# Gating moved ahead of the down products, experts 1 to 7 summed in PSUM, residual added in channel layout, and the engines' orders written anew

## The chip, the cores and the metric

One Trainium2 chip, eight NeuronCores. Every core runs the same program on its own share of the rows, and no core talks to another. The metric is the device time in microseconds of the slowest core.

## The reference, cut to what matters

Four samples pass through four blocks; all arithmetic is fp32.

```
h = concat(tok(x), txt(ids))            # 512 image rows and 77 text rows, 128 channels
h = h + linear_attention(layernorm(h))
h = h + ffn(layernorm(h))               # attention, then a dense mixture of 8 experts:
    y    = attention_output @ Wo
    gate = softmax(y @ gate_W + gate_b)             # one weight per row and expert
    hid  = gelu(einsum("bnd,edf->bnef", y, W1) + b1)
    eo   = einsum("bnef,efd->bned", hid, W2) + b2
    out  = einsum("bned,bne->bnd", eo, gate)        # sum over the experts
```

`tok` is four eight-channel attentions over 512 rows with a mix, `txt` is a transformer of four layers over 77 rows. The experts multiply (128 x 512) and (512 x 128) weights; the down product is linear in `hid`, so a row's gate may stand before or after it.

## The kernel before, in words

**Sharing.** Two cores share a sample. Each computes the token and linear attention for all 512 image rows (4 tiles of 128) and the whole text tower, and from the last attention's queries on only its own rows: 4 x 64 image rows and 39 text rows, 295 columns (`NROWS`), padded to 296 (`NALL`), held as channels x rows.

**Engines and orders.** There is no scheduler. Each engine runs a list of steps in strict order, and semaphores tie the engines together. Three lists exist: `image_steps`, `text_steps`, `expert_steps`. `run` builds an engine's order by merging the text list into the image list at places written out by hand (`TEXT_AFTER`: for each text step of that engine, the number of image steps ahead of it), and then appends the expert steps. `KEEP_WARM` names steps of TensorE ahead of which it issues so many extra bf16 products of 256 columns on a zero tile (`keep_warm`); they compute nothing. 18 more stand ahead of `project`; the table holds 148.

**Front.** `scores(u)` makes a score tile, VectorE takes its row maximum; after eight, `max_rows(0)` turns the maxima and VectorE adds them into `q2T` (L1334), which releases `turned(0)`. `turned(u)` makes transposed scores, ScalarE takes the exp, `values(u)` multiplies. Then come the linear attention (`lin_*`, `x_*` for text rows) and the last attention: `f_*` for the image rows, four query tiles n = 0..3, and `x_f_*` for the text rows. A text layer is `t_turn1` to `t_down`; its softmax is `t_shift_a/b` (L1542, L1544). Every fp32 matrix product shows as two instructions.

**Experts.** `up(e)` makes 4 products into four PSUM banks, ScalarE applies GELU into `hid` (L1182), `spread(e)` broadcasts expert e's gate over the channels (PSUM bank 4 or 5), ScalarE copies it to `gate_b`, `down(e)` makes 4 products into bank 2 or 3. VectorE (`gate_out`, L1501) forms `(down + b2) * gate` and L1504 adds it to `acc`. TensorE's order is up(e+1), spread(e+1), down(e), with down(6), down(7) last. `finish` turns `acc` back to rows by five transposes, VectorE adds the residual `seq` (L1510) and `seq_t` (L1512), and SP stores both (L431, L433).

**Normalising** (L1361) is one VectorE `tensor_scalar` with two pointer scalars, and `f_turn`, `f_query` and `x_f_turn` scale on VectorE (L1412, L1420, L1627).

Of the kernel before, what the change touches and what calls it, by code (L numbers as in the profile page):

```python
# [13 lines left out]
F32 = mybir.dt.float32  # L14
# [58 lines left out]
def image_steps():  # L73
# [40 lines left out]
    main.insert(main.index(("f_turn_keys", 1)) + 1, ("gate_weights", 0))  # L114
    return main
# [12 lines left out]
def expert_steps():  # L128

    steps = [("gate", 0), ("y", 0), ("gate_split", 0), ("up", 0), ("up", 1), ("gate_turn", 0)]  # L130
    for e in range(E):
        if e >= 1 and e + 1 < E:
            steps += [("up", e + 1), ("spread", e + 1)]
        steps.append(("down", e))
        if e == 0:
            steps += [("spread", 0), ("spread", 1)]
        steps.append(("gate_out", e))
# [1627 lines left out]
```

## Time and profile before

| | us |
|---|---|
| median of 3 runs (180.53 to 202.73) | 181.16 |
| the profiled execution, its time | 181.22 |
| its span, slowest core (core 4) | 179.4 |
| spans of the eight cores | 177.3 to 179.4 |
| TensorE busy | 164.8 |
| VectorE busy | 94.0 |
| ScalarE busy | 75.5 |
| GpSimd busy | 33.4 |

One execution was profiled, and the rows of the slowest core are read. The span runs from the first to the last instruction; 1.8 us of the execution's time lie outside it. "Idle before" is idle time of the engine ahead of an instruction, with what ended it. TensorE's time contains the extra products, which are no work.

### The profile page before, as it was taken

Reading aid. Unit: us, or ns where it says so; the run is one execution under the profiler, and the core shown is the slowest. Engines: PE = TensorE matmul, PEld = TensorE weight load, DVE = VectorE, ACT = ScalarE, POOL = GpSimd, SP = SyncE. Lnnn points to the kernel's source line nnn. Section 1 sums busy time; section 2 is a strip of 40 time slices with the busy share of each in tenths; the row PEclk is TensorE's granted clock in tenths of the full one; section 3 lists DMA queues with packets and bytes.
Section 4 is the critical chain, followed back from the end, with each engine's and each line's share of the span. In section 5 each row is a group of like instructions: output and inputs, shape, how many; then the busy total and the mean of one; then the engine's idle time right before and its main releaser. Section 6 shows DMA issues by size and latency. Waiting matters only on the chain.

```text
span 179.4 us, 3124 instructions; the slowest of 8 cores (177.3 to 179.4 us)
## 1 busy us (share of the span) xinstructions
PE 164.8 (92%) x1161; PEld 122.8 (68%) x1161; DVE 94.0 (52%) x253; ACT 75.5 (42%) x162; POOL 33.4 (19%) x72
## 2 busy tenths in 40 slices
PE   7898899999999989799989898899989999999971
PEld 5366588889898546375777885675757677777751
DVE  3178963676803866068675666685662412222242
ACT  2152327633376652722203603142463855555500
POOL 6034011200432141040034134513200000000000
PEclk9999999999999999999999999999999999999998
DMA  6759999994000000000000000000000000000001
GB/s 84 161 128 207 283 285 275 262 329 160 4 2 0 0 0 4 0 2 0 5 0 4 0 0 0 0 4 0 2 0 4 0 0 0 4 0 2 0 0 34
DMA packets 5227, 10.06 MB, mean 56 GB/s; under 512 B 1155, under 2 KB 1988, under 8 KB 5212
## 3 DMA queue, kind: packets, MB, share of 16 engines
q1 hardware_dynamic: 4948, 9.78, 20.4%
q8 instruction: 9, 0.15, 0.4%
q10 hardware_dynamic: 232, 0.04, 0.2%
q14 instruction: 6, 0.05, 0.1%
q0 software_dynamic: 32, 0.04, 0.1%
HBM read 9.71 MB, written 0.15 MB: 55 GB/s over the span
## 4 chain that ended last, share of the span: by engine, by line
PE 63%; issue 16%; DVE 9%; POOL 4%; DMA 3%; ACT 2%; DVEq 1%; POOLq 1%; SPq 0%
PE ps L568 58%; PE ps L565 5%; DMA xT<-in_xT 3%; POOL tx_rs L468 1%; POOLq L489 1%; DVE tkbd L1530 1%; POOL xf L490 1%; DVE xl L1361 1%; DVE nmax L1329 1%; POOL lqbd L483 1%; DVE fp L1457 0%; ACT fp L1157 0%; POOL xfr L468 0%; DVE tx_n L1361 0%; DVE tok_o L1347 0%
## 5 line engine op out<-in xcount | busy, mean ns | idle before, releaser
L568 PE MATMUL ps<-warm 128*128 128x252 bf16 (+2 forms) x138 | 25.7, 313 | 1.3 <-POOL warm L439 1.3
L1182 ACT ACTIVATE hid<-ps,cols 128x296 f32<-128x296 f32 x32 | 15.8, 506 | 9.1 <-PE ps L568 9.1
L568 PEld LDWEIGHTS ps<-warm 128*128 128x128 bf16 x138 | 13.8, 107 | 7.1 <-issue 2.3
L568 PE MATMUL ps<-y_all,w 128*128 128x296 f32 x64 | 17.2, 414 | 0.2 <-DVE y_all L1466 0.2
L568 PE MATMUL ps<-hid,w 128*128 128x296 f32 x64 | 17.1, 412 | 0.0
L568 PE MATMUL ps<-v_tok,probT 128*128 128x65 f32 x128 | 16.2, 270 | 0.2 <-ACT probT L1108 0.2
L568 PEld LDWEIGHTS ps<-v_tok,probT 128*128 128x128 f32 x128 | 15.8, 191 | 0.7 <-ACT probT L1108 0.5
L568 PEld LDWEIGHTS ps<-y_all,w 128*128 128x128 f32 x64 | 12.0, 190 | 4.2 <-DVE y_all L1466 0.6
L1108 ACT ACTIVATE probT<-ps 128x512 f32<-128x512 f32 x16 | 9.4, 593 | 13.0 <-PE ps L568 12.9
L568 PEld LDWEIGHTS ps<-hid,w 128*128 128x128 f32 x64 | 11.8, 190 | 3.3
L1501 DVE SCALAR_TENSOR_TENSOR gated<-ps,cols,gate_b 128x296 f32<-128x296 f32 x7 | 3.7, 526 | 19.4 <-PE ps L568 19.4
L1085 ACT ACT_TABLE_LOAD x9 | 11.5, 1283 | 0.2
L1329 DVE TENSOR_REDUCE nmax<-ps 128x1 f32<-128x512 f32 x16 | 10.7, 683 | 0.6 <-PE ps L568 0.5
L568 PEld LDWEIGHTS ps<-thT,txt_w 128*128 128x128 f32 x48 | 6.0, 191 | 3.9 <-ACT thT L1193 1.7
L568 PEld LDWEIGHTS ps<-lv,la 128*128 128x128 f32 x64 | 8.2, 191 | 0.8 <-DVE la L1380 0.4
L568 PE MATMUL ps<-lv,la 128*128 128x65 f32 x64 | 8.0, 271 | 0.2 <-DVE la L1380 0.2
L1566 DVE TENSOR_TENSOR tx<-ps,tx_res 77x128 f32<-77x128 f32 x8 | 2.3, 286 | 10.5 <-PE ps L568 10.5
L568 PE MATMUL ps<-q2T,kbd 128*128 128x256 f32 x32 | 7.7, 321 | 0.0
L568 PE MATMUL ps<-thT,txt_w 128*128 128x77 f32 x48 | 7.0, 283 | 0.4 <-ACT thT L1193 0.4
L1380 DVE TENSOR_TENSOR la<-ps,cst 128x1024 f32<-128x1024 f32 x4 | 4.9, 1218 | 4.3 <-PE ps L568 4.1
L568 PE MATMUL ps<-kbd,qT 128*128 128x512 f32 x16 | 6.7, 439 | 0.1
L1221 ACT ACTIVATE thT<-ps,cols 128x77 f32<-128x77 f32 x4 | 1.7, 416 | 11.1 <-PE ps L565 11.0
(289 smaller groups left out, 315.5 us busy)
## 6 DMA issues: line engine op xcount, KB each, us to landing
w<-in_w SPq DMA_DIRECT2D x16, 256.0 KB, 12.6
txt_w<-in_txt_w SPq DMA_DIRECT2D x3, 768.0 KB, 14.5
lin_w<-in_lin_w SPq DMA_DIRECT2D x1, 640.0 KB, 13.2
txt_w<-in_txt_w SPq DMA_DIRECT2D x1, 512.0 KB, 5.1
rows<-in_rows SPq DMA_DIRECT2D x1, 308.0 KB
ffn_w<-in_ffn_w SPq DMA_DIRECT2D x1, 260.0 KB, 12.9
tok_w<-in_tok_w SPq DMA_DIRECT2D x2, 128.0 KB, 3.5
xT<-in_xT SPq DMA_DIRECT2D x1, 256.0 KB, 4.6
```

Source lines behind the costliest of these rows:

```text
L468: return pool.tensor_tensor(dst, src, neghalf[0:rows_, 0:n], ALU.pow)
L483: pool.tensor_tensor(lqbd[:, i % 2, :, :], lq[:, i * P:(i + 1) * P].unsqueeze(1).broadcast_to([P, LH // 2, P]), part_col("hquad", 4).unsqu ...
L489: pool.drain()
L565: return pe.transpose(dst, src, cst[0:rows_in, CONST["ident"]:CONST["ident"] + rows_in])
L568: return pe.matmul(dst, lhsT, rhs, start=start, stop=stop, skip_group_check=True)
L1085: act.activation(unused[:, k:k + 1], nothing[:, :], function)
L1108: act.activation(probT[:, u % 3, :, :, :], ps[:, 2 + u % 2, :].rearrange("p (k t l) -> p k t l", k=2, t=2), ACT.Exp, scale=DQ ** -0.5).the ...
L1182: act.activation(hid[:, e % 2, f, :], ps[:, (0, 1, TA, TB)[f], 0:NALL], ACT.Gelu_apprx_tanh, bias=col("eb", e * EK + f)).then_inc(S["gelu" ...
L1329: dve.tensor_reduce(nmax[:, i, c:c + 1], ps[:, u % 2, :], AX.X, ALU.max, negate=True).then_inc(S["max_done"], 1)
L1380: dve.tensor_tensor(la[:, i % 2, :, :], ps[:, 0:2, :].rearrange("p g (h t) -> p (g h) t", h=LH // 2), const("c01", P).unsqueeze(1).broadca ...
L1501: dve.scalar_tensor_tensor(dst, ps[:, 2 + e % 2, 0:NALL], col("b2", e), gate_b[:, e % 2, :], ALU.add, ALU.mult).then_inc(S["acc_used"], 1)
L1566: dve.tensor_tensor(tx[:, :], ps[0:TXT, bank, 0:D], tx_res[:, :], ALU.add).then_inc(S["t_sum"], 1)
```

## The change

1. Expert 0 goes as before, but into bank 3 alone. For experts 1 to 7 a new VectorE step `gate_hidden(e)` multiplies each of the four `hid` tiles by the gate in PSUM (128 x 296), and `down(e)` adds its products onto bank 2 without clearing it, one sum over seven experts. `gate_out(e)` now only adds `b2 * gate` to `acc` and waits for no down product. Seven of the eight `gate_b` copies of ScalarE go; the second half of `gated` goes.
2. The residual is turned to channels: new step `turn_rows` (5 transposes on TensorE after `f_turn_probs(0)`, a 295-column copy on ScalarE), added once to `acc` in `gate_out(0)`. `y` now waits for that copy.
3. `finish`: VectorE adds bank 2 to `acc` in two parts (128 and 168 columns), each part is turned as soon as it is there, VectorE and ScalarE copy one result each, and three transfers of 64, 64 and 19.5 KB store the output instead of two of 128 and 19.5 KB. The host puts the rows back in place.
4. `f_turn`, the query scaling of `f_query` and `x_f_turn` move to ScalarE. Normalising becomes a `scalar_tensor_tensor` whose second operand is the rate broadcast along the row.
5. Some waits swap places within a step. `TEXT_AFTER` and `KEEP_WARM` are new: the table holds 120 in place of 148. The text bias of `t_up` stays as it is.

```diff
@@ image_steps, expert_steps
+    main.insert(main.index(("f_turn_probs", 0)) + 1, ("turn_rows", 0))
...
+        if e >= 1:
+            steps.append(("gate_hidden", e))
         steps.append(("down", e))
@@ KEEP_WARM
-    ('scores', 2): 11, ('scores', 3): 1, ('scores', 4): 12, ('t_turn1', 0): 2, ('t_project', 0): 1,
-    ('t_turn_a', 0): 5, ('t_turn_b', 0): 8, ('values', 0): 1, ('turned', 2): 4, ('t_turn2', 0): 1,
-    ('t_values', 1): 1, ('values', 8): 5, ('t_down', 1): 6, ('lin_keys', 0): 2, ('t_turn2', 2): 13, ('t_down', 2): 2, ('t_turn1', 3): 2, ('lin_state', 0): 2, ('t_turn_a', 3): 3, ('lin_scores', 2): 1, ('lin_turn_out', 3): 3, ('x_scores', 0): 2, ('x_project_out', 0): 9, ('f_lengths', 0): 6, ('f_turn_keys', 1): 3,
-    ('x_f_turn', 0): 2, ('x_f_kv', 0): 1, ('x_f_lengths', 0): 17, ('x_f_turn_keys', 0): 5, ('x_f_scores', 0): 4, ('f_turn_probs', 2): 5, ('x_f_turn_probs', 0): 2, ('f_turn_probs', 3): 2, ('gate', 0): 1, ('up', 0): 3
+    ('scores', 2): 14, ('scores', 3): 3, ('scores', 4): 10, ('scores', 5): 1, ('t_turn1', 0): 1, ('scores', 6): 1, ('max_rows', 0): 1, ('t_scores', 0): 4, ('scores', 10): 1, ('values', 2): 2, ('turned', 5): 1,
+    ('values', 8): 1, ('turned', 11): 2, ('t_turn_b', 1): 2, ('lin_turn', 0): 1, ('lin_scores', 0): 1,
+    ('t_out', 2): 2, ('t_up', 2): 1, ('lin_turn_out', 3): 8, ('f_turn', 0): 4, ('x_turn', 0): 5, ('f_kv', 0): 4, ('f_lengths', 0): 7, ('gate_weights', 0): 5, ('x_project_out', 0): 2, ('f_turn_probs', 0): 6,
+    ('x_f_kv', 0): 5, ('f_turn_probs', 1): 3, ('x_f_lengths', 0): 1, ('x_f_turn_keys', 0): 3, ('x_f_scores', 0): 2, ('f_values', 3): 2, ('x_f_turn_probs', 0): 4, ('x_f_values', 0): 4, ('up', 0): 6
@@ TEXT_AFTER, vector (the other three lists are new in the same way)
-    "vector": (5, 7, 9, 9, 10, 11, 12, 14, 15, 17, 22, 22, 24, 26, 27, 29, 35, 36, 36, 37, 39, 39, 39, 40, 40, 40, 41,
-        41, 43, 44, 44, 47, 48, 48, 48, 52, 52, 53, 55, 56, 59, 62, 64, 64, 66, 67, 67, 69, 71),
+    "vector": (6, 10, 11, 11, 12, 13, 16, 16, 20, 20, 27, 32, 33, 33, 33, 35, 35, 35, 36, 37, 39, 39, 40, 40, 41, 41,
+        44, 44, 46, 48, 48, 51, 52, 52, 52, 55, 55, 56, 57, 59, 62, 65, 65, 67, 67, 67, 70, 70),
@@ sync
-            sp.dma_start(out_img, seq[0:OWN, :, :]).then_inc(S["stored"], 16)
+            sp.dma_start(out_img[:, 0, :], out_rows[:, 0, :]).then_inc(S["stored"], 16)
+            sp.wait_ge(S["fin_copied"], 1)
+            sp.dma_start(out_img[:, 1, :], out_rows[:, 1, :]).then_inc(S["stored"], 16)
@@ tensor
+            def turn_rows(_):
+                pe.wait_ge(*x_at("dve", "f_moments"))
+                pe.wait_ge(S["rq_done"], 1)
+                pe.wait_ge(S["resid"], TT)
+                for i in range(TT):
+                    transpose(ps[:, 5, i * OWN:i * OWN + P], seq[:, i, :])
+                transpose(ps[:, 5, NOWN:NOWN + TXT], seq_t[:, :], TXT).then_inc(S["res_full"], 1)
@@ down
-                if e >= 2:
-                    pe.wait_ge(S["acc_used"], e - 1)
-                out = ps[:, 2 + e % 2, 0:NALL]
+                out = ps[:, 3 if e == 0 else 2, 0:NALL]
                 for f in range(EK):
-                    pe.wait_ge(S["gelu"], EK * e + f + 1)
-                    mm = product(out, w2[:, e * EK + f, :], hid[:, e % 2, f, :], start=(f == 0), stop=(f == EK - 1))
+                    if e == 0:
+                        pe.wait_ge(S["gelu"], f + 1)
+                    else:
+                        pe.wait_ge(S["hid_gated"], EK * (e - 1) + f + 1)
+                    mm = product(out, w2[:, e * EK + f, :], hid[:, e % 2, f, :], start=(e <= 1 and f == 0), stop=(e in (0, E - 1) and f == EK - 1))
@@ finish, tensor
-                for i in range(TT):
-                    mm = transpose(ps[0:OWN, 4, i * P:(i + 1) * P], acc[:, i * OWN:(i + 1) * OWN])
...
+                for k in range(2):
+                    pe.wait_ge(S["acc_done"], k + 1)
+                    transpose(ps[:, k, 0:D], acc[:, k * P:(k + 1) * P]).then_inc(S["fin_full"], 1)
+                transpose(ps[0:OWNT, TA, 0:D], acc[:, NOWN:NOWN + OWNT]).then_inc(S["fin_full"], 1)
@@ scalar
+            def f_turn(k):
+                act.wait_ge(S["ft_full"], k + 1)
+                half = slice(k * TOK // 2, (k + 1) * TOK // 2)
+                act.activation(fT[:, half], ps[:, 5, half], ACT.Identity, scale=col("fg"), bias=col("fc")).then_inc(S["ft_done"], 1)
@@ vector
-            def normalise(dst, x, mean, rate):
-                return dve.tensor_scalar(dst, x, mean, rate, ALU.subtract, ALU.mult)
+            def normalise(dst, x, mean, rate, n=P):
+                return dve.scalar_tensor_tensor(dst, x, mean, rate.broadcast_to([n, D]), ALU.subtract, ALU.mult)
...
+            def gate_hidden(e):
+                dve.wait_ge(S["gs_full"], e + 1)
+                for f in range(EK):
+                    dve.wait_ge(S["gelu"], EK * e + f + 1)
+                    dve.tensor_tensor(hid[:, e % 2, f, :], ps[:, 4 + e % 2, 0:NALL], hid[:, e % 2, f, :], ALU.mult).then_inc(S["hid_gated"], 1)
...
+                if e == 0:
+                    dve.wait_ge(S["down_full"], 1)
+                    dve.wait_ge(S["gs_done"], 1)
+                    dve.scalar_tensor_tensor(acc[:, :], ps[:, 3, 0:NALL], col("b2", 0), gate_b[:, :], ALU.add, ALU.mult)
                     dve.drain()
+                    dve.wait_ge(S["res_done"], 1)
+                    dve.tensor_tensor(acc[:, 0:NROWS], acc[:, 0:NROWS], resT[:, :], ALU.add)
+                else:
+                    dve.scalar_tensor_tensor(acc[:, :], ps[:, 4 + e % 2, 0:NALL], col("b2", e), acc[:, :], ALU.mult, ALU.add).then_inc(S["gs_used"], 1)
+                dve.drain()
 
             def finish(_):
+                dve.wait_ge(S["down_full"], E)
+                for part in (slice(0, P), slice(P, NALL)):
+                    dve.tensor_tensor(acc[:, part], ps[:, 2, part], acc[:, part], ALU.add).then_inc(S["acc_done"], 1)
                 dve.wait_ge(S["fin_full"], 1)
+                dve.tensor_copy(out_rows[:, 0, :], ps[:, 0, 0:D]).then_inc(S["fin_done"], 1)
+                dve.wait_ge(S["fin_full"], 3)
+                dve.tensor_copy(out_t[:, :], ps[0:OWNT, TA, 0:D]).then_inc(S["fin_done"], 1)
```

Under the new lists VectorE's steps at the start run scores 7, t_project 0, max_rows 0, t_shift_a 0, t_shift_b 0 (before: t_shift_a 0, t_shift_b 0, scores 7, t_turn_b 0, max_rows 0), and at the end of the front f_scores 3, f_turn_probs 2, f_turn_probs 3, x_f_scores 0 (before: x_f_scores 0, f_scores 3, f_turn_probs 2, x_f_turn_probs 0, f_turn_probs 3). On TensorE t_down 0 has moved from place 27 of the order to 35, and x_f_scores 0 from 144 to 148.

## Rows read from the trace of the kernel before

**Rows 1.** The page: busy time by engine, and the chain that ended last.

```profile
PE 164.8 (92%) x1161; PEld 122.8 (68%) x1161; DVE 94.0 (52%) x253; ACT 75.5 (42%) x162; POOL 33.4 (19%) x72
PE 63%; issue 16%; DVE 9%; POOL 4%; DMA 3%; ACT 2%; DVEq 1%; POOLq 1%; SPq 0%
```

**Rows 2.** Busy time by stretch: window and length, each engine (instructions), granted clock, DMA.

```profile
24.30:60.00 35.70, 35.50 (x300) 30.55 (x294) 19.88 (x56) 19.77 (x38) 6.69 (x15) 1.00 0.48 150
60.00:80.00 20.00, 17.69 (x123) 11.15 (x122) 10.98 (x31) 9.48 (x20) 5.81 (x8) 1.00 0.01 1
...
140.30:174.00 33.70, 33.59 (x139) 25.52 (x139) 7.89 (x21) 19.28 (x42) 0.00 (x0) 1.00 0.00 1
```

**Rows 3.** The extra products alone, by stretch: same columns as rows 2.

```profile
60.00:80.00 20.00, 2.14 (x9) 0.93 (x9) 0.00 (x0) 1.00 0.01 1
```

**Rows 4.** Timeline, last attention: start, length, engine, instruction (17 extra products in a row).

```profile
125.78 2.03 PE L568 MATMUL ps<-warm 128*128 128x256 bf16 x17
```

**Rows 5.** Timeline, VectorE: the text softmax and the end of the maxima.

```profile
19.73 0.47 DVE L1542 TENSOR_REDUCE tnm<-ps 77x4 f32<-77x308 f32 x1
...
23.58 0.41 DVE L1334 TENSOR_TENSOR q2T<-ps,qT 128x256 fp32r<-128x256 f32 x1
```

**Rows 6.** Timeline, end of the front: text softmax, last image tile, last copy.

```profile
131.95 0.77 DVE L1654 TENSOR_REDUCE xnm<-ps 78x1 f32<-78x589 f32 x1 [0.82 <-PE ps L568]
...
135.24 0.29 DVE L1457 TENSOR_SCALAR fp<-fp,fsum 128x128 f32<-128x128 f32 x1
...
137.99 0.20 ACT L1078 ACTIVATE foT<-ps 128x39 f32<-128x39 f32 x1 [1.17 <-PE ps L568]
```

**Rows 7.** Timeline, experts: the start (147 to 150 us) and one later expert.

```profile
147.57 0.53 DVE L1501 SCALAR_TENSOR_TENSOR acc<-ps,cols,gate_b 128x296 f32<-128x296 f32 x1 [2.19 <-ACT gate_b L1078]
...
149.12 2.15 PE L568 MATMUL ps<-hid,w 128*128 128x296 f32 x8
...
151.12 2.16 PE L568 MATMUL ps<-y_all,w 128*128 128x296 f32 x8
151.39 0.53 DVE L1501 SCALAR_TENSOR_TENSOR gated<-ps,cols,gate_b 128x296 f32<-128x296 f32 x1 [3.29 <-PE ps L568]
...
155.24 2.16 PE L568 MATMUL ps<-y_all,w 128*128 128x296 f32 x8
```

**Rows 8.** Timeline, the tail from the last down product to the last store.

```profile
174.00 0.53 DVE L1501 SCALAR_TENSOR_TENSOR gated<-ps,cols,gate_b 128x296 f32<-128x296 f32 x1 [0.91 <-PE ps L568]
...
175.14 0.74 PE L565 MATMUL ps<-cst,acc 128*64 128x128 f32 x5 [1.25 <-DVE acc L1504]
...
176.51 0.53 SPq L431 DMA_DIRECT2D out_img<-seq  x1
177.09 0.55 SPq L433 DMA_DIRECT2D out_txt<-seq_t  x1
```

**Rows 9.** VectorE's groups by shape: busy time, mean ns of one, idle before.

```profile
L1544 DVE TENSOR_TENSOR ts<-ps,tnm 77x308 f32<-77x308 f32 x8 | 3.8, 475 | 0.6
L1566 DVE TENSOR_TENSOR tx<-ps,tx_res 77x128 f32<-77x128 f32 x8 | 2.3, 286 | 10.5 <-PE ps L568 10.5
L1412 DVE TENSOR_SCALAR fT<-ps,cols 128x256 f32<-128x256 f32 x2 | 1.1, 544 | 0.7 <-PE ps L565 0.7
L1372 DVE SCALAR_TENSOR_TENSOR lk<-lmin,ps 128x256 f32<-128x256 f32 x2 | 0.8, 408 | 0.0
```

**Rows 10.** One line's instructions, L1361: count, ns shortest/median/longest, starts, form.

```profile
L1361 DVE TENSOR_SCALAR xl<-seq,mv,rs x4: 333/338/1068, 48.3 to 62.7; 128x128 f32<-128x128 f32 x4
```

**Rows 11.** ScalarE's groups by shape, same columns as rows 9.

```profile
L1193 ACT ACTIVATE thT<-ps,cols 128x77 f32<-128x77 f32 x4 | 1.7, 415 | 6.7 <-PE ps L565 6.7
L1078 ACT ACTIVATE fkT<-ps 128x256 f32<-128x256 f32 x2 | 0.8, 383 | 2.3 <-PE ps L565 2.3
L1078 ACT ACTIVATE sT_t<-ps 128x77 f32<-128x77 f32 x1 | 0.2, 236 | 4.6 <-PE ps L565 4.6
```

**Rows 12.** Span and mean granted TensorE clock of one other core.

```profile
core 2: 178.3 us, clock 0.982
```

More of the change, by code:

```diff
@@ L1066, in _ @@
                      lin_turn_out=lin_turn_out, lin_project=lin_project, f_turn=f_turn, f_kv=f_kv, f_query=f_query, f_lengths=f_lengths,
-                     f_turn_keys=f_turn_keys, f_scores=f_scores, f_turn_probs=f_turn_probs, f_values=f_values, y=y, gate=gate,
+                     turn_rows=turn_rows, f_turn_keys=f_turn_keys, f_scores=f_scores, f_turn_probs=f_turn_probs, f_values=f_values, y=y, gate=gate,
                      gate_turn=gate_turn, spread=spread, up=up, down=down, finish=finish, t_turn1=t_turn1, t_project=t_project,
@@ L1138, in f_query @@
             def f_query(_):
-                act.wait_ge(S["q_bd"], 1)
+                act.wait_ge(S["q_full"], 1)
                 act.wait_ge(S["zeroed"], 2)
+                for h in range(FH):
+                    part = slice(h * FD, (h + 1) * FD)
+                    op = act.activation(fqbd[part, :, h * OWN:(h + 1) * OWN], ps[part, 3, 0:NOWN].rearrange("p (t c) -> p t c", t=TT),
+                                        ACT.Identity, scale=qkg[part, :])
+                op.then_inc(S["q_bd"], 1)
                 for h in range(FH):
@@ L1145, in f_query, with turn_rows @@
                 copy(woT[:, :], ps[:, 3, NOWN:NOWN + P]).then_inc(S["wo_done"], 1)
+            def turn_rows(_):
+                act.wait_ge(S["res_full"], 1)
+                copy(resT[:, :], ps[:, 5, 0:NROWS]).then_inc(S["res_done"], 1)
             def f_turn_keys(k):
@@ L1244, in x_turn_out, with x_f_turn @@
                 copy(xoT[:, :, :], ps[:, TA, 0:4 * TXT].rearrange("p (g t) -> p g t", g=4)).then_inc(S["x_act"], 1)
+            def x_f_turn(_):
+                act.wait_ge(*x_at("pe", "turned_features"))
+                act.activation(fT_t[:, :], ps[:, TA, 0:TXT], ACT.Identity, scale=col("fg"), bias=col("fc")).then_inc(S["x_act"], 1)
             def x_f_kv(_):
@@ L1277, in _ @@
             run("scalar", dict(gate_weights=gate_weights, project=project, turned=turned, lin_turn=lin_turn, lin_keys=lin_keys, lin_values=lin_values, lin_turn_keys=lin_turn_keys,
-                     lin_turn_out=lin_turn_out, f_kv=f_kv, f_query=f_query, f_turn_keys=f_turn_keys, f_scores=f_scores,
-                     f_turn_probs=f_turn_probs, gate=gate, up=up, spread=spread, t_turn1=t_turn1, t_project=t_project,
+                     lin_turn_out=lin_turn_out, f_turn=f_turn, f_kv=f_kv, f_query=f_query, turn_rows=turn_rows, f_turn_keys=f_turn_keys, f_scores=f_scores,
+                     f_turn_probs=f_turn_probs, gate=gate, up=up, spread=spread, finish=finish, t_turn1=t_turn1, t_project=t_project,
                      t_shift_a=t_shift_a, t_shift_b=t_shift_b, t_turn_a=t_turn_a, t_turn2=t_turn2, t_up=t_up, x_turn=x_turn,
-                     x_project=x_project, x_values=x_values, x_turn_out=x_turn_out, x_f_kv=x_f_kv, x_f_lengths=x_f_lengths, x_f_turn_keys=x_f_turn_keys,
+                     x_project=x_project, x_values=x_values, x_turn_out=x_turn_out, x_f_turn=x_f_turn, x_f_kv=x_f_kv, x_f_lengths=x_f_lengths, x_f_turn_keys=x_f_turn_keys,
                      x_f_scores=x_f_scores, x_f_turn_probs=x_f_turn_probs, x_f_values=x_f_values))
@@ L1497, in gate_out @@
-                dve.wait_ge(S["down_full"], e + 1)
                 if e == 0:
+                    dve.wait_ge(S["down_full"], 1)
+                    dve.wait_ge(S["gs_done"], 1)
+                    dve.scalar_tensor_tensor(acc[:, :], ps[:, 3, 0:NALL], col("b2", 0), gate_b[:, :], ALU.add, ALU.mult)
                     dve.drain()
-                dst = acc[:, :] if e == 0 else gated[:, e % 2, :]
-                dve.scalar_tensor_tensor(dst, ps[:, 2 + e % 2, 0:NALL], col("b2", e), gate_b[:, e % 2, :], ALU.add, ALU.mult).then_inc(S["acc_used"], 1)
+                    dve.wait_ge(S["res_done"], 1)
```

108 lines of the change are left out of this document (43 added, 65 removed).

## The prediction

> **What bounds the kernel now.** I read the page first, then busy time by stretch, then the timeline of the stretches that the change touches, and last the groups by shape for prices. The page shows TensorE busy for 164.8 of 179.4 us, and the chain that ended last lies on TensorE for 63%, with 16% "issue" [rows 1]. VectorE is busy about half the time, so taking work off it is worth something only where TensorE waits for it. By stretch the kernel falls into two parts [rows 2]. The experts, 140.3 to 174.0 us, keep TensorE busy for 33.59 of 33.7 us: what VectorE and ScalarE do there is covered. The front, up to 140.3 us, has a packed middle (35.50 of 35.7 us from 24.3 on), but a loose stretch at 60 to 80 us: 17.69 us busy, of which 2.14 us are extra products [rows 2, 3]. So the slack of the front is its idle time plus its extra products, and the new orders aim there, while the new expert arithmetic can save only what lies at the stage's two ends.
>
> **Experts, the steady part.** One expert costs TensorE 155.24 - 151.12 = 4.12 us [rows 7]. The change removes and adds no product here; the eight gate products stay. VectorE now has four multiplications with one input in PSUM and one in SBUF. The same kind on 308 columns takes 0.475 us and on 128 columns 0.286 us, that is 1.05 ns per column [rows 9], so 0.46 us for 296. With the addition of `b2 * gate`, 0.53 us like L1501 [rows 7], VectorE has 4 x 0.46 + 0.53 = 2.4 us of work in 4.12 us. The gate of expert e+1 is in PSUM before `down(e)` starts, so the multiplications run beside `down(e)` and `up(e+2)`, about 4 us of cover for 1.9 us of work. Cost 0. Were that cover gone, `down` would start up to 1.9 us late per expert. ScalarE loses seven copies that lay under TensorE too: gain 0. The new order of waits on `spread` (for `gate_out` of two experts back) asks for something finished more than an expert earlier: 0.
>
> **Experts, the start.** Here the cover is thin. `gate_out(0)` starts at 147.57 us, and `down(1)` started at 149.12 us [rows 7]. Ahead of the first multiplication VectorE has 0.53 us for that and about 0.47 us for adding the residual (0.46 by the slope above), with gaps until 148.7 us; the first gated tile is there at 149.2 us, the others each 0.5 us later, and `down(1)` uses one each 0.5 us. It starts 0.1 us late and ends 0.2 us late: **+0.2 us**, bounds 0 and 1.9 (all four multiplications exposed). Queued behind it on TensorE is everything else of the experts, so this delay stays.
>
> **The tail.** The last down product ends at 174.0 us. Before, L1501 and L1504, five transposes (0.74 us), an addition and the store of the image rows at 176.51 us followed, and the last issue ended at 177.09 + 0.55 = 177.64 us [rows 8]. Now: the first 128 columns are added in 0.29 us [rows 9], done at 174.3; one transpose, at most 0.3 us, 174.65; a copy of 128 columns, again 0.29, 175.0; the first store is issued at about 175.1 us. The second part (0.33 us for 168 columns) and its copy on ScalarE run beside that. SP then issues three stores of 0.54 us each [rows 8]: the last ends at 176.7 us. The text store comes last as before. 177.64 - 176.7 = 0.94: **-1.0 us** with the smaller image transfer ahead of it. Bounds: -1.4 (the first store's own lead, 176.51 - 175.1) and -0.4 (one more issue of 0.54 us given back in full).
>
> **The residual.** `turn_rows` adds five transposes in the last attention, 0.74 us by the five of `finish` [rows 8], of which some 0.6 us is TensorE's own time; **+0.6 us** in the front unless it stands in a wait. It waits for the text rows' moments, and behind it on TensorE stand `f_scores(2)` and `x_f_turn`. The wait is for an addition (0.286 us, rows 9) and three shorter instructions, so up to 1.2 us where VectorE is late; beside it six extra products are placed, and I take 0. `y` waits for the copy of 295 columns, made many steps earlier: 0.
>
> **Steps moved to ScalarE, and normalising.** `f_turn` takes VectorE 0.544 us [rows 9]. ScalarE copies the same 256 columns in 0.383 us, and a scale and a bias from columns add 0.415 - 0.236 = 0.18 us [rows 11], so 0.56 us: no gain on the path. The query's two scalings and `x_f_turn` are alike, each within 0.1 us. VectorE is rid of 2.5 us in a stretch where it isn't the bound; I count 0, bounds -0.5 and +0.5. Normalising 128 columns takes 0.338 us [rows 10]. A `scalar_tensor_tensor` of 256 columns takes 0.408 us [rows 9], so 0.27 for 128, and a pointer scalar adds 0.08 (0.53 at 296 columns in rows 7 against 0.45 by the slope): 0.35 us. 0 again.
> One of the normalisings took 1.068 us in place of 0.338 [rows 10]: it stood 0.73 us while GpSimd worked. The Trainium skill (SBUF — State Buffer, "Who interferes with whom") says that a VectorE instruction with two SBUF inputs meets GpSimd's reads at the shared port as one in a two-port mode does; by it the new form keeps such stalls, and the sum stays; if the stall went, it would be 0.7 us less.
>
> **The orders.** This is the largest term and the least certain. The time of the front on TensorE is products + extra products + idle. The table of extra products falls from 148 to 120; six stand ahead of `up(0)` now and four stood there and at `gate`, so the front loses 144 - 114 = 30. Seventeen in a row took 2.03 us with the last one's latency of some 0.25 in it [rows 4], 0.11 us each: 3.3 us of TensorE's time less. If idle time stays as it was, the front gains 3.3; if each removed product leaves idle time behind, 0. A second count gives a reason for a gain: at the start VectorE now makes all eight maxima and `q2T` ahead of the text softmax. That softmax starts at 19.73 us and `q2T` came at 23.58 us [rows 5]; between stood two reductions, two additions and a copy of 0.47 us each, 2.35 us. The packed middle can start that much earlier, and the text layer, later by as much, runs under it. 3.3 and 2.35 less the 0.6 of the residual are 2.7 and 1.75; I take the middle, **-2.1 us** for the front with the residual in it. Bounds: +0.6, and -4.5 (half of the 2.3 us that TensorE idles from 60 to 80 us comes on top of 3.3).
>
> **Sum.** 179.4 - 2.1 + 0.2 - 1.0 = 176.5 us of span. 1.8 us lie outside the span in this execution, whose 181.22 us are the median's 181.16. **Forecast 178.3 us**, 1.6% less.
>
> **The rivals.**
> *The orders give more.* The stretch at 60 to 80 us is tightened too: 179.4 - 4.5 + 0.2 - 1.0 + 1.8 = 175.9 us. For it: idle and extra products together are 4.4 of 20 us there [rows 2, 3]. Against: from `lin_turn(0)` to the linear attention's second tile the lists are nearly the same as before, and text layer 2 is a chain of small steps there. Chance 0.20.
> *The orders give nothing.* Extra products turn into idle time and only tail and residual count: 179.4 + 0.6 + 0.2 - 1.0 + 1.8 = 181.0 us. For it: both orders are fitted, and the middle was packed before. Chance 0.17.
> *Slower: the text rows' softmax ends the front alone.* VectorE now does `x_f_scores` after the last image tile's `f_turn_probs`, no longer ahead of it. Its chain ran from 131.95 to 138.19 us, 6.2 us [rows 6]. VectorE was done with the last image tile at 135.5 us; started there, the chain ends at 141.7, 3.5 us later than now, if the image tiles are no earlier. 181.0 + 3.5 = 184.5 us. It makes the kernel slower than before from the point where the image tiles are less than 3.3 us earlier than now (3.5 + 0.6 + 0.2 - 1.0). Against: the text chain's matrix step stands only four places later, and ten extra products (1.1 us) after it bound the wait that the order itself expects. Chance 0.10, half of it above 184.8 because such a wait would also come in `turn_rows`.
> *Normalising costs twice.* The new form reads two fp32 tensors from SBUF. At one more ns per column, 15 times 128 columns, nearly all on the text chain, are 2.0 us: 180.3 us. Against: no row shows such a form of that size; `scalar_tensor_tensor` with PSUM runs at 1 ns per column. The Trainium skill (Vector Engine (DVE) Microarchitecture Reference, "Points that are easy to get wrong") says that this form with two SBUF sources that aren't bf16 has half the throughput. Chance 0.05.
> *The clock.* With 30 extra products fewer TensorE may fall from 2.4 to 1.2 GHz in a loose stretch. Core 2's mean clock of 0.982 [rows 12] is 0.018 x 2 x 178 = 6.4 us at the low level, and its span is at most 1.0 us above the shortest. As much again here: 179.3 us. All stretches that I read have 1.00 [rows 2]. Chance 0.05.
>
> **How the numbers follow.** The forecast has 0.43, its own range 176.8 to 179.8 us. For all cases 175.6 to 181.8 us leaves out the lower part of the first rival and the slower one, about 0.17 together. Two per cent, about what a measurement of this kernel can tell from no change, is 177.5 and 184.8 us. Faster: 0.20 from the first rival and a quarter of the forecast's 0.43, 0.30 together. Slower: 0.05 from the text chain and 0.02 for what I don't see. The rest, 0.63, is within.
>
> **What would show it.** Right: `q2T` near 21.3 us, `up(0)` near 138.2 us, TensorE without a gap from there to the end of `down(7)` but for some 0.2 us at `down(1)`, first store about 1.1 us after the last down product, and eight steady experts of 4.12 us. Wrong: `down(e)` waiting for L1504's successor in each expert; L1361 at 0.4 us or more; TensorE idle ahead of `x_f_values` by over 1 us; a clock below 1.00 before 174 us; `up(0)` at 140 us with the extra products' time found again as idle time between 24 and 80 us.

## The result, and the profile after

The changed kernel takes 183.58 us (median of 5 runs, 182.37 to 184.34), the kernel before 181.2 us beside it: ratio 1.0144, 95% interval 1.0075 to 1.0214. The forecast was 178.3 us. Ratios here and below are of undisturbed executions (in some, the cores of one whole die run at a lower clock, whatever the kernel; three of these five are left), medians and counts of cores are of all executions unless it is said otherwise, and a "whole core" is one whose mean granted clock is at least 0.996.

The first view is span and clock by core, of the changed kernel:

```profile
core 1: 176.0 us, clock 0.999
...
core 4: 180.5 us, clock 0.969
```

Two things happened at once. Core 1 went from 178.2 to 176.0 us, and the median span of all whole cores from 177.6 to 176.4 us: there the change is a gain. But core 4, at 180.5 us, lies 4.1 us above that median, with a lower mean clock, and the slowest core is the time. In the five runs 10 of 40 cores have a mean clock under 0.975, at least one in each run; of the kernel before it was 1 of 192 in the next comparison. The same stretches on core 4 (window and length, each engine with instructions, granted clock, DMA):

```profile
43.00:46.00 3.00, 2.33 (x34) 1.61 (x34) 1.18 (x3) 1.63 (x4) 1.67 (x5) 1.00 0.00 0
46.00:49.00 3.00, 3.00 (x29) 2.89 (x25) 1.40 (x4) 0.00 (x0) 0.00 (x0) 0.60 0.02 5
49.00:52.00 3.00, 3.00 (x17) 3.00 (x15) 1.26 (x5) 0.78 (x2) 1.00 (x2) 0.50 0.01 3
...
55.00:58.00 3.00, 3.00 (x22) 3.00 (x21) 0.00 (x0) 1.75 (x4) 0.00 (x0) 0.69 0.00 0
```

TensorE goes to its lower level, 1.2 GHz, at about 46.5 us and is back at 2.4 GHz ten microseconds later, and that in the packed middle, where it is the bound. What it did before it fell (timeline, TensorE, core 4):

```profile
43.39 0.50 PE L572 MATMUL ps<-cst,ts 77*77 77x77 f32 x4
43.72 0.38 PE L575 MATMUL ps<-warm 128*128 128x512 bf16 x1
44.74 0.50 PE L572 MATMUL ps<-cst,ts 77*77 77x77 f32 x4 [0.64 <-ACT ts L1238]
45.17 0.46 PE L575 MATMUL ps<-tpT,tv 77*32 77x77 f32 x8
...
46.47 1.88 PE L575 MATMUL ps<-v_tok,probT 128*128 128x65 f32 x8
48.88 0.77 PE L575 MATMUL ps<-q2T,kbd 128*128 128x256 f32 x2
```

It idles 0.64 us ahead of `t_turn_b(1)`, for the second half of a text softmax. Behind it come 1.7 us (44.74 to 46.47 us) of narrow work, `t_turn_b(1)` and the text products of `t_values(1)`. "Narrow" here is what the lines show as 77\*77 or 77\*32; "wide" is 128\*128, as in the extra products and the image products. The products that follow take 1.6 to 1.7 times as long as on a core that kept its clock. Core 1 is such a core. It has the same picture and the same 0.64 us idle:

```profile
44.37 0.50 PE L572 MATMUL ps<-cst,ts 77*77 77x77 f32 x4 [0.64 <-ACT ts L1238]
...
46.10 1.11 PE L575 MATMUL ps<-v_tok,probT 128*128 128x65 f32 x8
...
47.43 0.48 PE L575 MATMUL ps<-q2T,kbd 128*128 128x256 f32 x2
```

Now the front of core 1. The kernel before, core 1: first the extra products alone (the middle, and the sum from 24.3 to 138 us), then all work in the middle and from 24.3 to 138 us:

```profile
24.30:60.00 35.70, 3.33 (x14) 1.36 (x14) 0.00 (x0) 1.00 0.47 139
...
sum 113.70, PE 15.85 PEld 7.56 POOL 0.00; mean PE 3.17 PEld 1.51 POOL 0.00
...
24.30:60.00 35.70, 35.50 (x295) 30.55 (x295) 20.00 (x59) 19.43 (x39) 6.82 (x16) 1.00 0.47 139
...
24.30:138.00 113.70, 106.92 (x875) 81.74 (x875) 67.84 (x198) 47.94 (x106) 26.39 (x43) 1.00 0.15 45
```

The changed kernel, core 1, the same views:

```profile
24.30:60.00 35.70, 1.98 (x7) 0.70 (x7) 0.00 (x0) 1.00 0.42 129
...
sum 113.70, PE 13.11 PEld 5.51 POOL 0.00; mean PE 2.62 PEld 1.10 POOL 0.00
...
24.30:60.00 35.70, 33.98 (x277) 28.83 (x276) 19.22 (x59) 18.23 (x37) 7.18 (x16) 1.00 0.42 129
...
24.30:138.00 113.70, 104.77 (x848) 79.23 (x846) 66.20 (x194) 49.61 (x111) 26.41 (x43) 1.00 0.14 41
```

In the middle the extra products fell by 1.35 us (3.33 to 1.98) and idle time rose by 1.52 us (35.70 less busy: 0.20 to 1.72). From 24.3 to 138 us it is 2.74 us less of extra products, and idle time went from 6.8 to 8.9 us. Idle time grew by most of what was taken out, and one piece of it is the 0.64 us that core 4 shows.

The start did what the second count of the prediction said, and more. The kernel before, core 1 (timeline: first product, `q2T`, first product of the linear stage, `up(0)`), and then the changed kernel:

```profile
5.60 2.78 PE L568 MATMUL ps<-xT,tok_w 128*128 128x512 f32 x4 [0.34 <-DMA xT<-in_xT]
...
22.39 0.41 DVE L1334 TENSOR_TENSOR q2T<-ps,qT 128x256 fp32r<-128x256 f32 x1
...
57.05 0.60 PE L568 MATMUL ps<-sT,lin_w 128*128 128x256 f32 x2
...
139.10 2.76 PE L568 MATMUL ps<-y_all,w 128*128 128x296 f32 x10 [0.23 <-DVE y_all L1466]
```

```profile
5.06 1.90 PE L575 MATMUL ps<-xT,tok_w 128*128 128x512 f32 x4
...
17.75 0.41 DVE L1370 TENSOR_TENSOR q2T<-ps,qT 128x256 fp32r<-128x256 f32 x1
18.56 0.47 DVE L1575 TENSOR_REDUCE tnm<-ps 77x4 f32<-77x308 f32 x1 [0.39 <-PE ps L575]
...
56.54 0.59 PE L575 MATMUL ps<-sT,lin_w 128*128 128x256 f32 x2
```

Measured from the first product of a core, `q2T` came 16.8 us later before and 12.7 us later now. From `q2T` to the first product of the linear stage (`sT,lin_w`) it was 34.7 us and is 38.8 us: 4.1 us won, 4.1 us given back. That this is because the text layer only moved under the middle is my reading of the lists and not measured. From the core's first product to that place it is 51.45 before, 51.48 us now.

The experts, core 1: start and one steady period of 157.57 - 153.45 = 4.12 us (timeline):

```profile
138.23 1.01 PE L575 MATMUL ps<-y_all,w 128*128 128x296 f32 x3
...
146.10 0.47 DVE L1533 TENSOR_TENSOR acc<-acc,resT 128x295 f32<-128x295 f32 x1
146.71 1.58 DVE L1523 TENSOR_TENSOR hid<-ps,hid 128x296 f32<-128x296 f32 x4
147.23 2.01 PE L575 MATMUL ps<-hid,w 128*128 128x296 f32 x7
...
153.45 2.16 PE L575 MATMUL ps<-y_all,w 128*128 128x296 f32 x8
...
157.57 2.16 PE L575 MATMUL ps<-y_all,w 128*128 128x296 f32 x8
```

And the tail, the kernel before and then the changed one, both core 1:

```profile
171.77 0.91 PE L568 MATMUL ps<-hid,w 128*128 128x296 f32 x3
...
175.31 0.54 SPq L431 DMA_DIRECT2D out_img<-seq  x1
175.89 0.59 SPq L433 DMA_DIRECT2D out_txt<-seq_t  x1
```

```profile
172.14 0.53 DVE L1541 TENSOR_TENSOR acc<-ps,acc 128x128 f32<-128x128 f32 x2 [1.97 <-PE ps L575]
172.48 0.68 PE L572 MATMUL ps<-cst,acc 128*128 128x128 f32 x3 [0.39 <-DVE acc L1541]
...
173.17 0.35 SPq L436 DMA_DIRECT2D out_img<-out_rows  x1
173.56 0.43 SPq L438 DMA_DIRECT2D out_img<-out_rows  x1
174.04 0.45 SPq L440 DMA_DIRECT2D out_txt<-out_t  x1
```

The last down product of the changed kernel ends at 172.10 us. The first store comes 1.07 us later (before: 2.63 us), and the last issue ends 2.39 us later (before: 3.80 us).

### The profile page after: what moved, and what is told of

The parts are those of the page before. It is cut to its first block, busy times and chain, and to the rows that moved or that the text cites. A ratio compares the mean times of both kernels' runs of the same rounds, so it can differ in the third digit from the quotient of the medians.

```text
span 180.5 us, 3085 instructions; the slowest of 8 cores (175.5 to 180.5 us)
## 1 busy us (share of the span) xinstructions
PE 166.3 (92%) x1138; PEld 125.2 (69%) x1138; DVE 100.5 (56%) x272; ACT 76.2 (42%) x162; POOL 33.3 (18%) x72
## 4 chain that ended last, share of the span: by engine, by line
PE 68%; DVE 14%; issue 5%; POOL 3%; ACT 3%; DMA 3%; DVEq 2%; POOLq 1%; SPq 0%
PE ps L575 62%; PE ps L572 6%; DMA xT<-in_xT 3%; DVE nmax L1365 2%; DVE la L1416 1%; POOL tx_rs L475 1%; DVE tx_n L1397 1%; DVE tkbd L1563 1%; POOLq L496 1%; DVE tx L1599 1%; DVE xl L1397 1%; POOL rs_f L475 1%; DVEq L1340 1%; ACT fqbd L1163 1%; DVE st_f L1325 0%
## 5 line engine op out<-in xcount | busy, mean ns | idle before, releaser
L575 PE MATMUL ps<-warm 128*128 128x252 bf16 (+2 forms) x112 | 22.7, 321 | 1.3 <-POOL warm L446 1.3
L575 PE MATMUL ps<-v_tok,probT 128*128 128x65 f32 x128 | 18.9, 299 | 0.0
L575 PEld LDWEIGHTS ps<-v_tok,probT 128*128 128x128 f32 x128 | 18.4, 220 | 0.7 <-ACT probT L1123 0.3
L1523 DVE TENSOR_TENSOR hid<-ps,hid 128x296 f32<-128x296 f32 x28 | 11.1, 459 | 9.5 <-PE ps L575 9.2
L575 PEld LDWEIGHTS ps<-warm 128*128 128x128 bf16 x112 | 11.4, 109 | 6.7 <-issue 2.5
L575 PEld LDWEIGHTS ps<-thT,txt_w 128*128 128x128 f32 x48 | 7.3, 215 | 2.3 <-issue 1.6
L575 PE MATMUL ps<-q2T,kbd 128*128 128x256 f32 x32 | 8.7, 355 | 0.0
L1397 DVE SCALAR_TENSOR_TENSOR tx_n<-tx,tx_mv,tx_rs 77x128 f32<-77x128 f32 x9 | 3.9, 433 | 5.3 <-POOL tx_rs L475 5.3
L475 POOL TENSOR_TENSOR tx_rs<-tx_ve,neghalf 77x1 f32<-77x1 f32 x9 | 5.0, 550 | 9.3 <-DVE tx_ve L1329 9.3
```

What stands on the lines that cost most here:

```text
L475: return pool.tensor_tensor(dst, src, neghalf[0:rows_, 0:n], ALU.pow)
L575: return pe.matmul(dst, lhsT, rhs, start=start, stop=stop, skip_group_check=True)
L1397: return dve.scalar_tensor_tensor(dst, x, mean, rate.broadcast_to([n, D]), ALU.subtract, ALU.mult)
L1523: dve.tensor_tensor(hid[:, e % 2, f, :], ps[:, 4 + e % 2, 0:NALL], hid[:, e % 2, f, :], ALU.mult).then_inc(S["hid_gated"], 1)
```

## The experiments

Theory: the changed arithmetic gains what its tail says; the loss is the clock, and it falls because of the idle time ahead of `t_turn_b(1)`. Rivals: the orders themselves are worse; idle time alone does it anywhere; the new normalising form is at fault.

**Fill the idle time.**

```diff
-    ('values', 8): 1, ('turned', 11): 2, ('t_turn_b', 1): 2,
+    ('values', 8): 1, ('turned', 11): 2, ('t_turn_b', 1): 8,
```

> The changed kernel with six more extra products ahead of t_turn_b(1) (8 in place of 2), where TensorE stood idle for 0.64 us at 44 us and one core's clock then halved for some ten microseconds. Theory 'the clock': the idle time ahead of the packed middle is what lets the clock fall. Then the falls of about 10 us go from nearly all cores and executions, no core's mean clock is below 0.98, and the median falls from 183.6 to 178 to 179.5 us. Rival 'bad luck of cores': falls come anyway, whatever stands in the gap: median 183 to 184, mean clock of the slowest core 0.96 to 0.97. Either way an undisturbed core stays at 176.0 to 176.5 us, as six products of 0.11 us fit the 0.64 us.

180.98 us (12 runs, where at most 179.5 was expected), ratio to before 0.9959 (0.9925 to 0.9994); none of 96 cores under 0.975. TensorE is busy for 2.98 us of 43 to 46 us, and whole cores stand at 176.7 us. Six extra products of 0.12 us are worth 2.6 us of the kernel's time (183.58 less 180.98; 3.4 us by the undisturbed executions, whose median here is 180.22). Short falls of some 3 us (mean clock 0.975 to 0.993) stay on 20 of the 96 cores (73 of 192 of the kernel before beside it).

**The old orders with the new arithmetic.** `TEXT_AFTER` and `KEEP_WARM` of before (places counted anew where a step changed engine), all else as changed.

> All arithmetic of the changed kernel, with the orders and the extra products of the kernel before (turn_rows stays after f_turn_probs(0)). Theory: the new orders bring the 0.64 us gap and nothing for the front, and the new arithmetic brings 1.6 us at the tail, less 0.3 at the first gated expert, less up to 0.6 for turn_rows. Then undisturbed cores take 176.5 to 177.5 us, there are no falls of 10 us, and the median is 180 to 181, faster than the kernel before. Rival: the new arithmetic causes the loss (VectorE later, ScalarE's new steps on the path): 183 us or more, with the falls.

179.94 us (7 runs), ratio 0.9936 (0.9909 to 0.9963), none of 56 cores under 0.975, whole cores 176.3 us. So the arithmetic gains 0.6%, and the new orders turned that into a loss of 1.4%. On whole cores new orders (176.4) and old (176.3) are worth the same. This kernel keeps every change but the orders and has no long fall, so the arithmetic is not the cause.

**The same idle time in the kernel before.** There `values(8)` loses its five extra products.

```diff
-    ('t_values', 1): 1, ('values', 8): 5, ('t_down', 1): 6,
+    ('t_values', 1): 1, ('t_down', 1): 6,
```

> The kernel before without the five extra products ahead of values(8), which stand at the same place of the second text layer. Theory 'the clock': idle time of 0.5 to 0.7 us there, ahead of the packed middle, makes one core or more fall to half clock for about 10 us in most executions, and the kernel before becomes 183 to 185 us. Rival: the gap alone is harmless, the falls need the new arithmetic or orders: 181 us, clocks as before.

181.28 us (12 runs), ratio 0.9998 (0.9965 to 1.0031), none of 96 cores under 0.975, with this in its trace (timeline, core 1):

```profile
43.72 1.08 PE L568 MATMUL ps<-v_tok,probT 128*128 128x65 f32 x8 [0.71 <-ACT probT L1108]
```

Idle time of 0.71 us with wide image products behind it costs nothing. My theory needed more than idle time.

**The old normalising form in the changed kernel.**

```diff
-    return dve.scalar_tensor_tensor(dst, x, mean, rate.broadcast_to([n, D]), ALU.subtract, ALU.mult)
+    return dve.tensor_scalar(dst, x, mean, rate, ALU.subtract, ALU.mult)
```

> The changed kernel with normalising as one tensor_scalar with two pointer scalars again. L1397 took 0.433 us on average for the nine text normalisations against 0.363 before, so the text chain is up to 9 x 0.07 = 0.6 us shorter; the two long ones of xl (1.07 us before) tell whether the port stall differs. Theory: undisturbed cores 0 to 0.6 us shorter than 176.2, the falls stay, median 182.5 to 184. Rival: the form of this instruction is what made the kernel slower: 181 or less.

185.69 us (5 runs), ratio 1.0188 (1.0123 to 1.0253, from two undisturbed runs), 10 of 40 cores under 0.975: the falls stay without the new form. In the profiled run core 2 falls at the same place, between 46 and 57 us. The mean duration by groups is 421 ns for `tx_n` with the old form against 433 ns with the new one. The filled kernel (0 of 96) and this one (10 of 40) stood in one comparison on one chip.

**Move the step.** `t_turn_b(1)` and `t_values(1)` one image step later on TensorE, behind `values(10)`.

> The changed kernel with t_turn_b(1) and t_values(1) one image step later on TensorE, behind values(10), whose eight products then stand where TensorE idled for 0.64 us. Theory 'gap ahead of the text products': with work in the gap the falls of 10 us go, and the gap's time is won too: undisturbed cores 175.5 to 176.3 us, median 178.5 to 180.5. Rival: the extra products of the run before helped only because they are wide (128 x 256); the token products are 65 columns wide, so the falls stay and the median is 183 or more.

181.3 us (6 runs), ratio 0.9862 (0.9736 to 0.9989, from three undisturbed runs), none of their 24 cores under 0.975 (2 of 48 in all six), whole cores 176.4 us. 0.69 us of idle time stands later now, at 47 us: behind the narrow work and two wider products, and ahead of image products. The profiled run shows no fall there on any core.

**Build the picture into the kernel before.** Its `t_turn_b(1)` and `t_values(1)` earlier, behind image step 31 on TensorE (24 on VectorE), so that narrow products follow the idle time.

> The kernel before with t_turn_b(1) and t_values(1) two image steps earlier on TensorE (and the copy on VectorE with them), so that TensorE waits some 0.7 us for the second half of the text softmax and the narrow text products follow at once. Without extra products ahead of values(8) the same length of idle time, with the token products behind it, did nothing. Theory: idle time of 0.6 us or more right between the narrow transposes and the narrow text products is what the clock does not survive: falls of about 10 us on one core or more in most executions, 183 to 186 us. Rival: it is something else in the new orders: 181 to 182 us, no mean clock below 0.975.

183.6 us (12 runs), ratio 1.0061 (1.001 to 1.0112), whole cores at 179.6 us: slower by its order alone, with none of the 64 cores of undisturbed runs under 0.975. (In all twelve runs it is 8 of 96, cores 4 to 7 in two of them; of the kernel before beside it 28 of 232.) Its timeline, core 1:

```profile
39.47 0.50 PE L562 MATMUL ps<-cst,ts 77*77 77x77 f32 x4 [0.62 <-ACT ts L1203]
39.80 0.27 PE L565 MATMUL ps<-warm 128*128 128x252 bf16 x1
40.01 0.46 PE L565 MATMUL ps<-tpT,tv 77*32 77x77 f32 x8
```

So 0.62 us and the narrow run behind it were not enough in this place, and the expectation failed. What differs: one extra product more behind the transposes, 0.02 us less of idle time, and the work ahead. Which of them decides was not tried.

**What stands behind the idle time.** Six extra products behind `t_turn_b(1)`; the idle time stays.

```diff
-    ('t_turn_b', 1): 2, ('lin_turn', 0): 1,
+    ('t_turn_b', 1): 2, ('t_values', 1): 6, ('lin_turn', 0): 1,
```

> The changed kernel with six extra products right behind the narrow transposes that follow the idle 0.64 us, ahead of the narrow text products. The idle time itself stays. Theory (the idle time and the run of narrow text products behind it, together, bring TensorE's clock down): the falls to 1.2 GHz of about 10 us go, no core under 0.975, median near 180.8 us (176.4 of the undisturbed cores, 0.6 us for the extra products less what they hide of the wait for the copies, and the 3.6 us that lay between undisturbed span and time in the run that filled the idle time). Rival (what happened ahead of and in the idle time has already decided): falls stay, about 10 of 40 cores under 0.975, median near 184 us.

180.7 us (12 runs), ratio 0.9972 (0.9936 to 1.0009); none of 96 cores under 0.975. Timeline, core 1:

```profile
44.13 0.50 PE L572 MATMUL ps<-cst,ts 77*77 77x77 f32 x4 [0.64 <-ACT ts L1238]
44.47 0.81 PE L575 MATMUL ps<-warm 128*128 128x512 bf16 x3
45.21 0.46 PE L575 MATMUL ps<-tpT,tv 77*32 77x77 f32 x8
```

The same 0.64 us is harmless here with wide products behind it. Up to the end of the idle time both kernels are the same, so the idle time alone had not decided anything; in the changed kernel it takes the narrow run behind it as well.

**More idle time.** The three extra products ahead of it are taken out.

```diff
-    ('values', 8): 1, ('turned', 11): 2, ('t_turn_b', 1): 2, ('lin_turn', 0): 1,
+    ('turned', 11): 2, ('lin_turn', 0): 1,
```

> The changed kernel without the three extra products ahead of the idle time (one ahead of values 8, two ahead of the narrow transposes): idle time 0.64 us grows to about 0.95 us. Theory (idle time in this place sets how often the clock falls): more cores under 0.975 than the 10 of 40 of the changed kernel, near half of them, median 184 to 186 us; undisturbed cores the same 176.4 us, since nothing later moves. Rival (the length has no part, it is the order of the narrow products alone): share of about a quarter as before, median 183.6 us.

186.85 us (4 runs) against 180.8 us: three small products less cost 3 us more than in the changed kernel. (One of the four runs counts as undisturbed, so there is no ratio; it took 186.77 us.) 23 of 32 cores are under 0.975, at least five in each run, and whole cores stand at 176.5 us as before. Core 0 of the profiled run: its clock, its stretch from 58 to 60 us, and the idle time:

```profile
core 0: 181.7 us, clock 0.962
```

```profile
58.00:60.00 2.00, 2.00 (x11) 1.91 (x11) 0.41 (x2) 0.58 (x3) 0.13 (x1) 0.50 0.00 0
```

```profile
44.57 0.50 PE L572 MATMUL ps<-cst,ts 77*77 77x77 f32 x4 [0.86 <-ACT ts L1238]
```

0.86 us in place of 0.64 us takes the share from a quarter to nearly three quarters, and core 0 is still at half clock at 60 us; cores 4 and 6 are until about 66 us. All six fallen cores of the profiled run fall between 45.5 and 47.5 us. Filled, 0.64 and 0.86 us give 0 of 96, 10 of 40 and 23 of 32. This run and the one before it (0 of 96) stood in one comparison on one chip.

**What the inner gates are worth.** Old orders, gates on the experts' outputs as before; turned residual and split finish kept.

> Old orders, turned residual and split finish kept, but the gates applied to each expert's output as in the kernel before, with acc complete only after two more VectorE instructions. Separates the parts of the new arithmetic. Theory: the tail loses again the 0.53 us of the multiplication and its gap (store 1.65 us after the last down product, not 1.07), the start of the experts wins 0.28 back (33.6 us from the first up product to the last down product, not 33.87): undisturbed cores 176.6, median 180.2. Most of the 1.3 us gain is then the turned residual with the split finish, and not the inner gates. Rival: the PSUM sum carries the gain, and this kernel is as slow as the one before, 177.5 and 181.3 us.

180.49 us (12 runs), ratio 0.9913 (0.9863 to 0.9962), whole cores 176.8 us against 176.3 us with the inner gates. The ratio does not tell it from the inner gates' 0.9936; the places do. From `up(0)` to the last down product it takes 33.58 us against 33.87, from there to the first store 1.76 us against 1.07. So of the 1.56 us won in the tail, 0.87 are the turned residual and the split finish, and 0.69 the sum in PSUM, of which 0.29 is paid at the first gated expert. (These are single profiled executions.)

**The residual one expert later.** Old orders; the addition of `resT` moves from `gate_out(0)` to `gate_out(1)`.

```diff
-                    dve.wait_ge(S["res_done"], 1)
-                    dve.tensor_tensor(acc[:, 0:NROWS], acc[:, 0:NROWS], resT[:, :], ALU.add)
...
+                if e == 1:
+                    dve.drain()
+                    dve.wait_ge(S["res_done"], 1)
+                    dve.tensor_tensor(acc[:, 0:NROWS], acc[:, 0:NROWS], resT[:, :], ALU.add)
```

> Old orders and all new arithmetic, with the residual added after the first gated expert (in gate_out(1)) and not ahead of it. The residual's 0.47 us goes from the path of down(1): theory 33.6 us from the first up product to the last down product, not 33.87, undisturbed cores 176.0, median 179.6. Rival: down(1) waits for the gate in PSUM or the GELU, and nothing changes: 33.87, 179.9.

179.91 us (12 runs), ratio 0.9903 (0.986 to 0.9945), whole cores 176.0 us, `up(0)` to the last down product 33.58 us. The 0.29 us are back: it was the addition of `resT` ahead of the first gated tile that cost them. Cores 1, 5 and 6 show a short fall, this time in the loose stretch. Core 1, clock 0.987:

```profile
72.69 1.82 PE L571 MATMUL ps<-lqbd,lk 64*128 64x512 f32 x4 [0.88 <-ACT lktok L1089]
```

```profile
72.00:76.00 4.00, 3.31 (x11) 1.69 (x12) 1.23 (x1) 2.43 (x5) 1.04 (x1) 0.62 0.00 0
```

**Fill that one too.** The kernel of the run before with six extra products ahead of `lin_scores(0)`.

```diff
-    ('t_down', 2): 2, ('t_turn1', 3): 2,
+    ('t_down', 2): 2, ('lin_scores', 0): 6, ('t_turn1', 3): 2,
```

> The kernel with the orders of before, the changed arithmetic and the residual added behind the second expert, plus six extra products (0.7 us) in the idle 0.88 us ahead of the first score products of the linear stage at 72.7 us, behind which the short falls of 3 us were seen. Theory (the short falls also come behind an idle TensorE and go when it is filled): cores between 0.975 and 0.993 under 1 in 20 in place of 1 in 8 to 1 in 4, the median nearer the undisturbed span, 179.3 us; undisturbed cores 176.0 us. Rival (the short falls have several places, as 0.3 to 0.5 us idle stand at 61, 70 and 79 us too): their share stays and the time is 179.9 us.

178.41 us (6 runs), ratio 0.9884 (0.9836 to 0.9932): the lowest time of all, 1.2% under the kernel before, though the interval overlaps that of the run before (0.9903). In its five undisturbed runs one of 40 cores has a mean clock under 0.993; it was 18 of 64 without the six products, and 22 of 112 of the kernel before beside it. The sixth took 183.81 us, with two cores at 0.96, as one run of the kernel before beside it has too; those falls were not looked into. The line in question, core 1:

```profile
72.53 1.13 PE L571 MATMUL ps<-lqbd,lk 64*128 64x512 f32 x4 [0.23 <-ACT lktok L1089]
```

1.13 us in place of 1.82 us.

**The new orders with the same mends.**

```diff
-    ('t_turn_b', 1): 2, ('lin_turn', 0): 1, ('lin_scores', 0): 1,
+    ('t_turn_b', 1): 8, ('lin_turn', 0): 1, ('lin_scores', 0): 1, ('lin_out', 0): 4,
```

> The changed kernel, new orders kept, with what the runs so far mended: the idle 0.64 us filled (8 extra products in place of 2), 4 more extra products ahead of the first output products of the linear stage (0.57 us idle at 72 us in the kernel that filled only the first place), the residual added behind the second expert. Theory (the new orders give nothing of their own once the clock is whole, they move the same work): undisturbed cores near 176.4 us (176.7 less 0.3 for the residual), time 179.5 to 180.3 us, 1 to 2 us above the same mends in the old orders (178.4 us). Rival (the orders are worth what their search found, and the old fill alone hid it): undisturbed cores at or under 175.8 us and a time at or under 178.4 us. No core under 0.975 by either.

182.16 us (6 runs) against 184.03 us of the kernel before beside it. There is no ratio, as cores 4 to 7 of both kernels have mean clocks of at most 0.984 in every execution. On cores 0 to 3 alone the slowest is at 177.4 us against 179.4 us before; with the same mends in the old orders it was 176.4 against 178.3 us, also about 2.0 us. By the median of these four cores it is 0.9 us here and 1.8 us there. None of 48 cores is under 0.975, and whole cores stand at 176.1 us (175.8 in the old orders). So once they are filled the new orders cost little or nothing; that they give something is not shown.

## Why the prediction was wrong

**What failed first: the clock rival.** It was priced at +1.0 us, by the 1.0 us that core 2 was above the shortest span [rows 12], and had a chance of 0.05. The direction was right (fewer extra products, clock falls), the place and the size were not. The fall came in the packed middle and not in a loose stretch, lasted ten microseconds in one piece, left its core 4.1 us above the whole ones and, since some core fell in every run, cost 2.6 us of the kernel's time. The 6.4 us at the low level that the prediction read off core 2 were not one fall. This is its loose stretch (window, engines, clock), which the prediction, reading core 4 alone, did not look at:

```profile
60.00:80.00 20.00, 17.60 (x123) 11.01 (x123) 9.47 (x26) 8.24 (x16) 4.94 (x7) 0.91 0.00 1
```

A clock of 0.91 is 3.6 us at half speed, and the rest lies behind 140 us. So I priced a fall by what short ones had cost, one of them in a stretch with slack. The row that could have warned was [rows 2]: a middle with 35.50 of 35.7 us busy is full only with the 3.3 us of extra products in it (core 1), and there little slack can take up half clock.

**What failed second: "The orders", -2.1 us for the front.** On core 1 from first product to `up(0)` it is 133.50 before and 133.17 us now: -0.3 us, with the residual in it. The first count (3.3 us of products removed) went back into idle time: 2.74 us less of extra products, 2.2 us more idle. The second (2.35 us at the start, measured 4.1) was given back whole before 57 us. I had weighed both counts as gains and taken their middle (it is 2.2, I wrote 2.1); the rival *the orders give nothing* (181.0 us, 0.17) is what happened to the orders on whole cores. Behind both errors is one step: I asked how much time extra products take, not what they stand in for.

**The terms that held.** Experts, the steady part: 4.12 us, as said, with multiplications of 458 ns (0.46 said) and additions of 517 ns (0.53 said). The start: 33.58 to 33.87 us, +0.29 for +0.2; the weight load of `down(1)` waited 0.38 us for the first gated tile. The tail, whose sum ran to the end of the last issue, was undersized: 3.80 before and 2.39 us now are -1.4 for -1.0 us, at its bound of -1.4. Up to the first store it is -1.56 us, where the bound said -1.4. The three stores take 0.35 to 0.45 us each, not 0.54, and the first transpose starts 0.38 us after the last product. The residual: with the old orders the stretch from `sT,lin_w` to `up(0)` is 82.1 us against 82.05, so `turn_rows` and the steps moved to ScalarE cost under 0.1 us together, for +0.6 and 0. What made up for the 0.66 us that the transposes take there is not shown. In the new orders TensorE idles 0.38 us ahead of its first transpose, for VectorE.

**Normalising.** 0.35 us was said. By one line's instructions, L1397 of the changed kernel, core 1:

```profile
L1397 DVE SCALAR_TENSOR_TENSOR xl<-seq,mv,rs x4: 340/343/1131, 47.1 to 61.1; 128x128 f32<-128x128 f32 x4
```

The rival *normalising costs twice* is refuted: 343 ns against 338 [rows 10]. The rule of the Trainium skill behind it (Vector Engine (DVE) Microarchitecture Reference, "Points that are easy to get wrong": half the throughput with two SBUF sources that aren't bf16) doesn't show at 128 columns of fp32. The longest took 1131 ns in place of 1068, at 61.1 us, while GpSimd worked from 61.03 us on: the stall beside GpSimd stayed, as the rule of the Trainium skill on the shared port (SBUF — State Buffer, "Who interferes with whom") has it.

**The other rival.** *The text rows' softmax ends the front alone*: its maximum starts at 131.07 us and its last copy `foT` comes at 135.92 us, where [rows 6] had 131.95 and 137.99. It is still the last thing that TensorE waits for ahead of the gates, 0.39 us, but it came no later than before.

**The sum.** With the measured terms, core 1 is -0.3 (front) + 0.3 (start) - 1.4 (tail) = -1.4 us, near the 1.2 us of the whole cores; the other 0.5 us of its own 2.2 are an earlier first product, which waited 0.34 us for its input before. The kernel's time rose by 2.4 us all the same. Without the fall, the prediction's 178.3 us would still have been low: 180.98 us filled, 179.94 us in the old orders. That the last mends bring 178.41 us is luck for the forecast: it has the old orders, and other terms than the sum.

## What to carry to other kernels

An extra product that keeps TensorE busy isn't slack. Before one is taken out, ask whether it leaves idle time, what stands on either side of it, and price a fall by where it would lie: in this packed stretch ten microseconds at 1.2 GHz cost 4 us. And read the clock of every core over several executions: the time is that of the slowest of eight, so what one core in four suffers, nearly every run pays. A gain at the start of a stage counts only if it is still there at the stage's end: here 4.1 us were gone by 57 us.

## What the runs showed of the hardware

In this order of work, TensorE went to 1.2 GHz for ten microseconds behind 0.64 us idle and 1.7 us of narrow work; by their mean clocks (under 0.975) 10 of 40 cores fell, and 23 of 32 with 0.86 us idle, for up to twenty microseconds; with six wide products in the idle time or right behind it, on none of 96 each. 0.71 us idle ahead of wide products did nothing (0 of 96), nor did 0.62 us ahead of narrow ones at 39.5 us in the other order (0 of 64). So neither the length of idle time nor what follows it tells the fall alone, and what else counts stays open. During the fall TensorE was busy for 3.00 of each 3 us all the same.
